# Edge keys stored first, x and the weights loaded after the matrix is cleared, window 0 ahead of the mixer's pieces

## The chip, the cores and the metric

One core of one Trainium2 chip. The metric is the device time of the whole program in microseconds (us), the median of several executions.

## The reference, cut to what matters

Two graph layers over 3125 nodes of 256 features and 53125 edges. In each, a graph convolution and a linear-attention mixer ("mix") read the same normalised x; an expert layer follows.

```python
xn = _layernorm(x)
x = x + gnn0(xn, edge_weight, src, dst) + mix0(xn)      # gnn0: three sparse products
x = x + moe0(_layernorm(x))
xn = _layernorm(x)
x = x + gnn1(xn, edge_index) + mix1(xn)                 # gnn1: two, by edge counts
x = x + moe1(_layernorm(x))

def _spmm(edge_weight, edge_row, edge_col, support):    # one of gnn0's products
    msgs = edge_weight[:, None] * support[edge_col]
    return jax.ops.segment_sum(msgs, edge_row, num_segments=N)
```

## The kernel before

The sparse products run as dense ones: GpSimd clears a matrix of cells in DRAM (`weight_cells`, 25 strips of 1.6 MB, and one spare strip), and then adds every edge's weight to its cell by indirect DMAs of 128 edges each. Edges go in 26 windows of 2048 (16 columns of 128). Since two edges of one window may have one cell, DVE first matches the window's keys (cell numbers) against the whole window's keys, which SP stores to DRAM and loads back broadcast to all partitions (`match`); DVE builds one-hot matrices (`spread`), and TensorE and ScalarE sum the weights of equal keys (`pair_sums`). GpSimd takes a window when its sums are there, the matrix is clear and the window before has landed; a second run over all windows then fills `count_cells`, which SP clears strip by strip. Between the matches and spreads, DVE, TensorE and ScalarE run the pieces of mixer 0 (`layer0`), one piece ahead of each match and each spread. When the weight run ends, SP streams the cells in and TensorE does the products (L740); the expert layer's slots wait for the count run.

Of the kernel before, what the change touches and what calls it, by code (L numbers as in the profile page):

```python
# [15 lines left out]
NT = N // TP  # L16
# [3 lines left out]
P = 128  # L20
CH = 416
WC = 16
NW = CH // WC
# [38 lines left out]
def advance(steps, n=1):  # L62
    for _ in range(n):
        next(steps, None)


def program(nc, a, out):
    with ExitStack() as ctx:
        def sb(name, shape, dt=F32):
            return ctx.enter_context(nc.sbuf_tensor(name, shape, dt))  # L70
# [3 lines left out]
        def S(name):  # L74
            if name not in sems:
                sems[name] = ctx.enter_context(nc.semaphore(name))
            return sems[name]

        def dram(name, shape, dt=F32):
            return nc.dram_tensor(name, shape, dt, kind="Internal").ap()  # L80
# [43 lines left out]
        rows, at = {}, {"L0": 0, "L1": 0}  # L124
# [18 lines left out]
        key = sb("key", [P, CH])  # L143
# [23 lines left out]
        key_row = [big[:, at_acc + k * WC * P:at_acc + (k + 1) * WC * P] for k in range(2)]  # L167
# [18 lines left out]
        def bank(b, n=1):  # L186
            return ps[:, b * 512:(b + n) * 512]
# [27 lines left out]
        Zd = dram("zero_strip", [P, STRIP])  # L215
        Kd = dram("keys", [NW, P, WC])
        Xs = dram("slot_rows", [MB * P, D])
        Ys = dram("slot_results", [MB * P, D])
        strip_of = {n: t[0:CELLS, :].rearrange("(m p x) o -> m p (x o)", m=NT, p=P) for n, t in (("w", Aw), ("c", Ac))}
# [20 lines left out]
        def _(sp):  # L240
            sp.dma_start(edge[0].bitcast(I32), a["src"]).then_inc(S("edges_in"), 16)
            sp.dma_start(edge[1].bitcast(I32), a["dst"]).then_inc(S("edges_in"), 16)
            sp.dma_start(wts[:, :], a["edge_weight"]).then_inc(S("edges_in"), 16)
            xr = a["x"].rearrange("(t p) f -> p t f", p=TP)
            for lo, hi in ((0, 112), (112, TP)):
                sp.dma_start(X[lo:hi, :, :], xr[lo:hi, :, :]).then_inc(S("x_in"), 16)
# [7 lines left out]
            sp.dma_start(row_store[:, :], a["L0_rows"].partition_broadcast(P)).then_inc(S("L0_weights"), 16)  # L254
            sp.dma_start(cols[:, :], a["L0_cols"]).then_inc(S("L0_weights"), 16)

            sp.wait_ge(S("keys"), 1)
            sp.dma_start(Kd.rearrange("w p j -> p w j"), key[:, :].rearrange("p (w j) -> p w j", w=NW)).then_inc(S("keys_out"), 16)
            sp.wait_ge(S("keys_out"), 16)
            for w in range(NW):  # L260
                if w >= 2:
                    sp.wait_ge(S("matched"), w - 1)
                sp.dma_start(key_row[w % 2], Kd[w, :, :].rearrange("p j -> (p j)").partition_broadcast(P)).then_inc(S(f"rows{w % 2}"), 16)
                if w == 2:
                    sp.wait_ge(S("zero_w"), 16 * (NT + 1))
                if w >= 2:
                    sp.dma_start(strip_of["c"][w - 2], Zd).then_inc(S("zero_c"), 16)
            sp.dma_start(strip_of["c"][NW - 2], Zd).then_inc(S("zero_c"), 16)

            def chunks(h):  # L270
# [115 lines left out]
        def _(act):  # L386
            A = nc.scalar

            def ln_std(p, i, mem):

                act.wait_ge(S(p + "_var"), i + 1)
                A.activation(ln_mem[mem][2][:, :], ln_mem[mem][1][:, :, 1], ACT.Sqrt, bias=eps[0:TP, :]).then_inc(S(p + "_std"), 1)
# [6 lines left out]
            def mix1(L, i):  # L399

                q = i + (0 if L == "L0" else NB)
                to = H if L == "L0" else ACC
                transposed("m1_tr", q, "m1_aT")
                yield
                yield
                act.wait_ge(S("m1_head"), q + 1)
                if L == "L0" and i == 2:
                    act.wait_ge(S("zero_w"), 16 * (NT + 1))
                A.activation(tiles(to, i)[:, 0:4, 0:D], halves(5)[:, 0:4, :], ACT.Copy).then_inc(S("m1_head_out"), 1)
                act.wait_ge(S("m1_min"), q + 1)  # L410
                A.activation(r5, b5, ACT.Exp).then_inc(S("m1_exp"), 1)
                yield
                act.wait_ge(S("m1_tail"), q + 1)
                A.activation(tiles(to, i)[:, 4:5, 0:D], halves(5)[:, 0:1, :], ACT.Copy).then_inc(S("support"), 1)
                yield
                yield

            def mix2(L, i):
                q = i + (0 if L == "L0" else NB)
                transposed("m2_tr", q, "m2_aT")  # L420
                yield
                act.wait_ge(S("m2_q"), q + 1)
                for k in range(2):
                    if L == "L0":
                        ins = A.activation(pT[:, k, :, :], strips[:, k, :, :], ACT.Relu, bias=cols[:, k:k + 1])
                    else:
                        ins = A.activation(pT[:, k, :, :], strips[:, k, :, :], ACT.Relu)
                ins.then_inc(S("m2_relu"), 1)
                yield
                act.wait_ge(S("m2_min"), q + 1)  # L430
                A.activation(bT, bT, ACT.Exp).then_inc(S("m2_exp"), 1)
                yield
                if L == "L0":
                    transposed("m2_ttr", i, "m2_tT")
                yield
                yield
                ln_std("m2a", q, "mix")
                transposed("m2_x1tr", q, "m2_x1T")
                yield
                fn, h0 = FN[L], (0 if L == "L0" else FN["L0"] * NB)  # L440
                for f in range(fn):
                    act.wait_ge(S("m2_hp"), i * fn + h0 + f + 1)
                    A.activation(hT[:, f, :, :], pair(f % 2), ACT.Relu if L == "L0" else ACT.Gelu,
                                 bias=cols[:, 2 + f:3 + f]).then_inc(S("m2_h"), 1)
                yield
                yield
                ln_std("m2b", q, "mix")
                yield

            def pair_sums(w):  # L450
                act.wait_ge(S("hot_used"), 2 * w + 2)
                c = slice(w * WC, (w + 1) * WC)
                A.activation(wts[:, c], bank(7)[:, 0:WC], ACT.Copy)
                A.activation(cnt[:, c], bank(7)[:, WC:2 * WC], ACT.Copy).then_inc(S("pair_sums"), 1)

            def layer0():
                for i in range(NB):
                    ln_std("norm", i, "mix")
                    yield
                for i in range(NB):  # L460
                    yield from mix1("L0", i)
                yield
                for i in range(NB):
                    yield from mix2("L0", i)

            act.wait_ge(S("constants"), NCONST)
            act.wait_ge(S("L0_weights"), 16 * 9)
            steps = layer0()
            for x, w in PIECES:
                advance(steps)  # L470
                if x == "A" and w:
                    pair_sums(w - 1)
            pair_sums(NW - 1)
            for _ in steps:
                pass
# [69 lines left out]
            steps = iter(())  # L545
            for m in range(NT):
# [4 lines left out]
                if m % BT == 0:  # L551
                    steps = mix2("L1", m // BT)
# [35 lines left out]
        def _(pe):  # L588
# [107 lines left out]
            def pair_sums(w):  # L696
                if w:
                    pe.wait_ge(S("pair_sums"), w)
                for k in range(2):
                    pe.wait_ge(S("hot"), 2 * w + k + 1)  # L700
                    for j in range(HALF):
                        ins = T.matmul(bank(7)[:, 0:2 * WC], hot[k][:, j, :], owc[w % 2][:, k * HALF + j, :],  # L702
                                       start=(k == 0 and j == 0), stop=(k == 1 and j == HALF - 1))
                    ins.then_inc(S("hot_used"), 1)

            def layer0():
                for i in range(NB):
                    yield
                for i in range(NB):
                    yield from mix1("L0", i)  # L710
                pe.wait_ge(S("m2_kvbd"), 1)
                yield
                for i in range(NB):
                    yield from mix2("L0", i)

            pe.wait_ge(S("constants"), NCONST)
            pe.wait_ge(S("L0_weights"), 16 * 9)
            steps = layer0()
            for x, w in PIECES:
                advance(steps)  # L720
                if x == "A" and w:
                    pair_sums(w - 1)
            pair_sums(NW - 1)
            for _ in steps:
                pass
# [183 lines left out]
        def _(dve):  # L909
# [203 lines left out]

            steps = layer0()
            for x, w in PIECES:
                advance(steps)
                if x == "A":
                    match(w)
                else:
                    spread(w)  # L1120
# [142 lines left out]
            for i in range(NB):  # L1263
                steps = mix2("L1", i)
# [104 lines left out]
```

## Time and profile before

| what | value |
| --- | --- |
| time, median of 3 runs | 3538.57 us (3529.68 to 3548.34) |
| profiled execution | 3549.21 us |
| its span | 3547.2 us |
| GpSimd busy | 1497.8 us, 42% of the span |
| TensorE busy (matmul) | 2674.8 us, 75% |
| chain that ended last: GpSimd's adds, weight and count run (L355) | 18% and 17% |
| weight run, first and last add | 154.7 and 1043.3 us |
| count run, first and last add | 1045.2 and 1913.7 us |
| waits of the weight run for a window to land (L355), 23 times, in all | 68.4 us |
| DMA, mean of 20 to 100 us | 425 to 427 GB/s, all engines busy |

A busy share is an average over stages with different limits. Here the start (0 to 155 us) is full of DMA and has almost no computation; then GpSimd's adds run without a pause to 1915 us, and TensorE's products beside them from 1046 us. The chain of waits names what released each step, followed back from the last instruction.

### The profile page before, as it was taken

To read this page: it belongs to the slowest core of one execution; us is meant where nothing else is said; L and a number is where in the kernel's file an instruction comes from. 1 tells how busy PE (TensorE), PEld (TensorE's weight loads), DVE (VectorE), ACT (ScalarE), POOL (GpSimd) and SP (SyncE) were. 2 spreads that over 40 slices of the span, in tenths; PEclk is the share of its full clock that TensorE was granted. 3 is DMA by queue.
4 is the path that set the end of the run, shared out by engine and by line. 5 is a ranking of instruction groups with operands and counts; after the bars stand their busy time and mean duration, and the time that the engine had idled before them with its cause. 6 is when DMAs were issued, how large, how long until landed. Compare 5 with 4: busy or idle time off the path is not lost.

```text
span 3547.2 us, 32199 instructions
## 1 busy us (share of the span) xinstructions
PE 2674.8 (75%) x12586; PEld 2253.6 (64%) x12586; DVE 983.2 (28%) x2301; ACT 437.0 (12%) x782; POOL 1497.8 (42%) x1040
## 2 busy tenths in 40 slices
PE   0288677766219999999992388835499989999698
PEld 0177655555218888888882377734388877777475
DVE  0577654422200000000112000034411214544334
ACT  0011111111000000000000133211101111122122
POOL 2276687777777777777777411160000000000000
PEclk9986577677659999999995699966799999999799
DMA  9765444222236666666665588830054423333000
GB/s 397 259 203 155 120 90 108 1 1 1 30 43 148 149 151 147 151 150 146 140 141 126 194 296 282 287 92 10 11 152 132 138 86 103 104 102 91 27 15 22
DMA packets 244466, 443.40 MB, mean 125 GB/s; under 512 B 145218, under 2 KB 172064, under 8 KB 228312
## 3 DMA queue, kind: packets, MB, share of 16 engines
q1 hardware_dynamic: 104728, 377.77, 33.4%
q0 software_dynamic: 139616, 63.91, 13.8%
q8 instruction: 88, 1.44, 0.2%
q14 instruction: 34, 0.28, 0.0%
HBM read 380.71 MB, written 109.14 MB: 138 GB/s over the span
## 4 chain that ended last, share of the span: by engine, by line
POOL 37%; PE 28%; issue 11%; DMA 10%; DVE 9%; SPq 3%; ACT 1%; POOLq 0%; DVEq 0%; ACTq 0%
POOL weight_cells L355 18%; POOL count_cells L355 17%; PE PS L740 10%; PE PS L613 4%; DMA count_cells<-cnt,addr 3%; DMA hid<-slot_rows 3%; PE PS L786 3%; PE PS L601 3%; DMA weight_cells<-wts,addr 3%; PE PS L890 2%; PE PS L794 2%; POOL slot_rows L367 2%; SPq L250 1%; DVE stats_mix L916 1%; SPq L254 1%
## 5 line engine op out<-in xcount | busy, mean ns | idle before, releaser
L740 PE MATMUL PS<-big,hid 125*125 125x256 f32 (+1 forms) x6250 | 1365.5, 380 | 144.8 <-DMA hid<-weight_cells 138.6
L740 PEld LDWEIGHTS PS<-big,hid 125*125 125x125 f32 x6250 | 1171.8, 188 | 325.6 <-issue 144.0
L355 POOL DMA_INDIRECT weight_cells<-wts,addr x416 | 675.0, 1623 | 350.5 <-issue 146.7
L355 POOL DMA_INDIRECT count_cells<-cnt,addr x416 | 644.8, 1550 | 225.6 <-issue 142.8
L702 PE MATMUL PS<-hid,big 128*128 128x32 f32 x832 | 142.6, 343 | 186.3 <-DVE big L1079 181.2
L702 PEld LDWEIGHTS PS<-hid,big 128*128 128x128 f32 x832 | 143.3, 270 | 188.5 <-issue 182.3
L952 DVE TENSOR_TENSOR X<-X,big 125x1280 f32<-125x1280 f32 x20 | 29.9, 1493 | 649.7 <-ACT big L483 642.8
L376 POOL DMA_DIRECT2D slot_results<-hid x64 | 34.5, 540 | 292.8 <-DVE hid L1208 292.8
L786 PE MATMUL PS<-hid,big 128*128 128x128 f32 x1024 | 142.4, 298 | 2.0
L777 PE MATMUL PS<-ident,hid 128*128 128x128 f32 x128 | 27.0, 295 | 151.2 <-DMA hid<-slot_rows 151.2
L786 PEld LDWEIGHTS PS<-hid,big 128*128 128x128 f32 x1024 | 134.0, 211 | 9.7 <-issue 9.6
L594 PE MATMUL PS<-ident,XN 125*128 125x125 f32 x250 | 45.0, 347 | 118.8 <-DVE XN L938 74.5
L1208 DVE TENSOR_TENSOR hid<-PS,b 128x256 f32<-128x256 f32 x64 | 27.2, 425 | 382.8 <-PE PS L794 382.8
L613 PE MATMUL PS<-aT,w_L_w 128*128 128x500 f32 (+1 forms) x400 | 119.6, 461 | 5.2 <-ACT aT L397 5.2
L777 PEld LDWEIGHTS PS<-ident,hid 128*128 128x128 f32 x128 | 15.7, 147 | 168.2 <-DMA hid<-slot_rows 108.4
L794 PE MATMUL PS<-big,hid 128*128 128x256 f32 x512 | 121.0, 379 | 0.0
L1055 DVE FIND_INDEX8 hid<-key,big 128x8 uint32<-128x2048 f32 x52 | 118.2, 2285 | 0.0
L594 PEld LDWEIGHTS PS<-ident,XN 125*128 125x128 f32 x250 | 39.6, 188 | 122.7 <-DVE XN L938 75.8
L613 PEld LDWEIGHTS PS<-aT,w_L_w 128*128 128x128 f32 x400 | 66.9, 206 | 58.9 <-issue 51.8
L483 ACT ACTIVATE big<-PS 125x256 f32<-125x256 f32 x50 | 19.2, 385 | 657.4 <-PE PS L740 657.4
L794 PEld LDWEIGHTS PS<-big,hid 128*128 128x128 f32 x512 | 92.7, 191 | 10.0
L397 ACT ACTIVATE aT<-PS 128x1250 f32<-128x1250 f32 x45 | 54.5, 1211 | 353.8 <-PE PS L594 353.8
(228 smaller groups left out, 2751.6 us busy)
## 6 DMA issues: line engine op xcount, KB each, us to landing
hid<-weight_cells SPq DMA_DIRECT2D x150, 500.0 KB, 3.6
big<-in_L_experts SPq DMA_DIRECT2D x66, 1026.0 KB, 5.6
hid<-count_cells SPq DMA_DIRECT2D x100, 500.0 KB, 3.5
hid<-weight_cells SPq DMA_DIRECT2D x75, 562.5 KB, 3.8
weight_cells<-big POOLq DMA_DIRECT2D x25, 1562.5 KB, 53.5
count_cells<-zero_strip SPq DMA_DIRECT2D x25, 1562.5 KB
hid<-count_cells SPq DMA_DIRECT2D x50, 562.5 KB, 3.6
big<-keys SPq DMA_DIRECT2D x26, 1024.0 KB, 4.7
```

What stands on the lines that cost most here:

```text
L355: g.indirect_dma_start(to, bass.IndirectOffsetOnAxis(ap=addr[:, j:j + 1], axis=0), value[:, j:j + 1], None, compute_op=ALU.add).then_inc(S ...
L367: g.indirect_dma_start(Xs, bass.IndirectOffsetOnAxis(ap=pos[:, j, t:t + 1], axis=0), XN[:, t, :], None).then_inc(S("slots_filled"), 16)
L397: A.activation(aT[:, :, :, :], strips, ACT.Copy).then_inc(S(to), 1)
L594: ins = T.transpose(strips[:, k, s, :], src[:, s, k * P:(k + 1) * P], ident[0:TP, 0:TP])
L601: ins = T.matmul(out_(s), aT[:, k, s, :], w[:, k, 0:n], start=(k == 0), stop=(k == 1))
L613: ins = T.matmul(dst, w[:, k, f * P:(f + 1) * P], src[:, k, s:s + n, :], start=(k == 0), stop=(k == 1))
L702: ins = T.matmul(bank(7)[:, 0:2 * WC], hot[k][:, j, :], owc[w % 2][:, k * HALF + j, :], start=(k == 0 and j == 0), stop=(k == 1 and j == H ...
L740: ins = T.matmul(bank(HB0 + q % HBN)[0:TP, 0:n], ring(k % RING, CHW)[0:TP, (d - lo) * TP:(d - lo + 1) * TP], HOP_IN[h][:, d, 0:n], start=( ...
L786: ins = T.matmul(bank(2 * s + 1)[:, f * P:(f + 1) * P], wexp[:, s, k * F + f * P:k * F + (f + 1) * P], xTb[:, s, k, :], start=(k == 0), st ...
L794: ins = T.matmul(bank(2 * s)[:, 2 * P:4 * P], hTb[:, s, f, :], wexp[:, s, 2 * F + f * D:2 * F + (f + 1) * D], start=(f == 0), stop=(f == 3))
L890: ins = T.matmul(halves(0)[:, s, :], hT[:, 4 * j + f, s, :], wexp[:, j, 2 * F + f * D:2 * F + (f + 1) * D], start=(f == 0), stop=(f == 3))
L1055: ins = V.max_index(first_i[:, h * 8:h * 8 + 8].bitcast(U32), kw[:, h * 8:h * 8 + 8], key_row[w % 2])
```

## The change

SP stores the keys as soon as they are there and loads the key rows of windows 0 and 1; it then waits for the whole clearing and only then loads x, the weights, the bias rows and the columns. Keys of window 2 and on, and the clearing of `count_cells`, follow as before. On DVE, TensorE and ScalarE the pieces of the mixer start with window 1: match and spread of window 0 have none ahead of them, the sums of a window precede the mixer's piece, and the waits for the weights move into the first piece.

```diff
--- before.py
+++ after.py
@@ -241,6 +241,16 @@
             sp.dma_start(edge[0].bitcast(I32), a["src"]).then_inc(S("edges_in"), 16)
             sp.dma_start(edge[1].bitcast(I32), a["dst"]).then_inc(S("edges_in"), 16)
             sp.dma_start(wts[:, :], a["edge_weight"]).then_inc(S("edges_in"), 16)
+            sp.wait_ge(S("keys"), 1)
+            sp.dma_start(Kd.rearrange("w p j -> p w j"), key[:, :].rearrange("p (w j) -> p w j", w=NW)).then_inc(S("keys_out"), 16)
+            sp.wait_ge(S("keys_out"), 16)
+
+            def window_keys(w):
+                sp.dma_start(key_row[w % 2], Kd[w, :, :].rearrange("p j -> (p j)").partition_broadcast(P)).then_inc(S(f"rows{w % 2}"), 16)
+
+            window_keys(0)
+            window_keys(1)
+            sp.wait_ge(S("zero_w"), 16 * (NT + 1))
             xr = a["x"].rearrange("(t p) f -> p t f", p=TP)
             for lo, hi in ((0, 112), (112, TP)):
                 sp.dma_start(X[lo:hi, :, :], xr[lo:hi, :, :]).then_inc(S("x_in"), 16)
@@ -254,17 +264,10 @@
             sp.dma_start(row_store[:, :], a["L0_rows"].partition_broadcast(P)).then_inc(S("L0_weights"), 16)
             sp.dma_start(cols[:, :], a["L0_cols"]).then_inc(S("L0_weights"), 16)
 
-            sp.wait_ge(S("keys"), 1)
-            sp.dma_start(Kd.rearrange("w p j -> p w j"), key[:, :].rearrange("p (w j) -> p w j", w=NW)).then_inc(S("keys_out"), 16)
-            sp.wait_ge(S("keys_out"), 16)
-            for w in range(NW):
-                if w >= 2:
-                    sp.wait_ge(S("matched"), w - 1)
-                sp.dma_start(key_row[w % 2], Kd[w, :, :].rearrange("p j -> (p j)").partition_broadcast(P)).then_inc(S(f"rows{w % 2}"), 16)
-                if w == 2:
-                    sp.wait_ge(S("zero_w"), 16 * (NT + 1))
-                if w >= 2:
-                    sp.dma_start(strip_of["c"][w - 2], Zd).then_inc(S("zero_c"), 16)
+            for w in range(2, NW):
+                sp.wait_ge(S("matched"), w - 1)
+                window_keys(w)
+                sp.dma_start(strip_of["c"][w - 2], Zd).then_inc(S("zero_c"), 16)
             sp.dma_start(strip_of["c"][NW - 2], Zd).then_inc(S("zero_c"), 16)
 
             def chunks(h):
@@ -454,6 +457,7 @@
                 A.activation(cnt[:, c], bank(7)[:, WC:2 * WC], ACT.Copy).then_inc(S("pair_sums"), 1)
 
             def layer0():
+                act.wait_ge(S("L0_weights"), 16 * 9)
                 for i in range(NB):
                     ln_std("norm", i, "mix")
                     yield
@@ -464,12 +468,12 @@
                     yield from mix2("L0", i)
 
             act.wait_ge(S("constants"), NCONST)
-            act.wait_ge(S("L0_weights"), 16 * 9)
             steps = layer0()
             for x, w in PIECES:
-                advance(steps)
                 if x == "A" and w:
                     pair_sums(w - 1)
+                if w:
+                    advance(steps)
             pair_sums(NW - 1)
             for _ in steps:
                 pass
@@ -704,6 +708,7 @@
                     ins.then_inc(S("hot_used"), 1)
 
             def layer0():
+                pe.wait_ge(S("L0_weights"), 16 * 9)
                 for i in range(NB):
                     yield
                 for i in range(NB):
@@ -714,12 +719,12 @@
                     yield from mix2("L0", i)
 
             pe.wait_ge(S("constants"), NCONST)
-            pe.wait_ge(S("L0_weights"), 16 * 9)
             steps = layer0()
             for x, w in PIECES:
-                advance(steps)
                 if x == "A" and w:
                     pair_sums(w - 1)
+                if w:
+                    advance(steps)
             pair_sums(NW - 1)
             for _ in steps:
                 pass
@@ -1113,7 +1118,8 @@
 
             steps = layer0()
             for x, w in PIECES:
-                advance(steps)
+                if w:
+                    advance(steps)
                 if x == "A":
                     match(w)
                 else:
```

## Rows read from the trace of the kernel before

**Rows 1.** Timeline, start; start us, us, engine, line, operation [idle before, releaser].

```profile
10.99 0.59 DVE L1094 TENSOR_TENSOR key<-big 128x416 f32<-128x416 f32 x1
...
18.79 0.53 POOL L344 DMA_DIRECT2D zero_strip<-big  x1
...
28.07 7.15 SPq L250 DMA_DIRECT2D w_L_wq<-in_L_wq  x1
...
109.68 3.56 SPq L258 DMA_DIRECT2D keys<-key  x1
...
126.98 0.27 DVE L982 MEMSET kvacc<- 128x258 f32 x1 [114.77 <-DMA cols<-in_L_cols]
...
154.72 1.66 POOL L355 DMA_INDIRECT weight_cells<-wts,addr  x1 [135.40 <-ACT cnt L454]
...
191.68 1.93 POOL L355 DMA_INDIRECT weight_cells<-wts,addr  x1 [5.76 <-issue]
```

**Rows 2.** DMA view, 0 to 160 us; KB each, us to landing.

```profile
zero_strip<-big POOLq DMA_DIRECT2D x1, 1562.5 KB, 103.0
```

## The prediction

> The time is set by GpSimd's two serial runs of indirect adds. The products start when the weight run ends, and the count run follows on the same engine. So the question is how much earlier the windows of 16 adds run.
>
> Before, window 0 starts at 154.7 us [rows 1], and nothing but order holds it there: the keys are computed at 11.6 us, but SP reaches their store only at 109.7 us, behind x and the weights, and DVE runs a mixer piece before the match [rows 1]. The clearing itself lands at 18.8 + 103 = 122 us [rows 2].
>
> After, the clearing shares its DMA engines with about 2.3 MB of keys and key rows, in place of 8.1 MB of x and weights; at 425 GB/s that is 14 us less, an estimate: it ends near 108 us. The store is 26*128 pieces of 64 bytes. Beside the clearing SP got rid of 256 rows of a weight in 7.15 us [rows 1], 0.45 us for each of an engine's 16; for 208 pieces an engine that is 93 us at most, and I estimate 50 to 90 us, likeliest 65. Rows then land near 85 us and the sums of window 0 near 102 us. Window 0 then starts near 110 us, 45 us earlier.
>
> Window 1 does not keep all of that. x and the weights now start at 108 us; 8.1 MB take 20 to 30 us, so they land near 135 us. DVE runs a mixer piece before match 1, and from the landed weights to the first add it took 127.0 to 154.7, 27.7 us [rows 1]. Window 1 then starts at 163 us instead of 191.7 us [rows 1]: 29 us earlier. GpSimd's own pace, 191.7 - 154.7 = 37 us a window [rows 1], would allow 147 us, so the weights decide. From there GpSimd is the slower side, and both runs, with all behind them, move by 29 us: 3538.6 - 29 = 3510 us.
>
> The strongest way to no gain or worse: the key store crawls beside the clearing and lands after it, near 125 us, x and weights queue behind it, window 1 starts at about 192 us or later, and the heavier traffic under the first adds costs some more, giving 3545 us.
>
> Predicted 3510 us, range 3494 to 3532; faster by over 0.5% 0.74, within 0.5% 0.21, slower 0.05.

## The result, and the profile after

The changed kernel takes 3551.94 us (median of 22 runs, 3543.57 to 3562.99) against 3542.27 us before (22 runs): ratio 1.0032, 95% interval 1.0023 to 1.0041. It is slower, by 10 us; 3510 us was forecast.

The page after, part 4 and the first groups of part 5 (columns as on the page before). The chain now runs for 37% of the span on TensorE and 14% on DVE (28% and 9% before) and for 26% on GpSimd (37% before); GpSimd's weight run has fallen from 18% to 7%.

```profile
PE 37%; POOL 26%; DVE 14%; issue 9%; DMA 8%; another core or an unknown queue 3%; ACT 2%; SPq 1%; POOLq 0%; DVEq 0%; ACTq 0%
POOL count_cells L358 17%; PE PS L745 10%; POOL weight_cells L358 7%; PE PS L605 5%; PE PS L617 5%; PE PS L706 4%; DMA hid<-slot_rows 3%; DMA count_cells<-cnt,addr 3%; PE PS L791 3%; PE PS L895 2%; PE PS L799 2%; POOL slot_rows L370 2%; DVE
...
L745 PE MATMUL PS<-big,hid 125*125 125x256 f32 (+1 forms) x6250 | 1365.5, 380 | 32.1 <-DMA hid<-weight_cells 26.1
...
L358 POOL DMA_INDIRECT weight_cells<-wts,addr x416 | 668.2, 1606 | 355.9 <-ACT cnt L457 144.5
```

The timeline after, start (start us, us, engine, line, operation, idle before and its releaser), with the lines that answer to [rows 1]. The keys' store is now issued at 11.2 us, and SP gets on only at 107.3 us.

```profile
10.57 0.59 DVE L1099 TENSOR_TENSOR key<-big 128x416 f32<-128x416 f32 x1
...
11.20 0.39 SPq L245 DMA_DIRECT2D keys<-key  x1
...
18.90 0.53 POOL L347 DMA_DIRECT2D zero_strip<-big  x1
107.31 1.02 SPq L249 DMA_DIRECT2D big<-keys  x2
...
113.44 0.09 DVE L1060 MATCH_VALUE_LOAD hid<-key,big 128x8 f32 x1 [101.32 <-DMA big<-keys]
...
131.61 1.66 POOL L358 DMA_INDIRECT weight_cells<-wts,addr  x1 [112.17 <-ACT cnt L457]
...
148.13 0.27 DVE L987 MEMSET kvacc<- 128x258 f32 x1 [25.02 <-DMA cols<-in_L_cols]
...
175.25 1.54 POOL L358 DMA_INDIRECT weight_cells<-wts,addr  x1 [14.09 <-ACT cnt L457]
```

The DMA view after, 0 to 160 us, which answers to [rows 2]: the clearing lands at 18.9 + 91.1 = 110 us (122 us before), and the store of 208 KB takes 96.1 us beside it.

```profile
zero_strip<-big POOLq DMA_DIRECT2D x1, 1562.5 KB, 91.1
...
keys<-key SPq DMA_DIRECT2D x1, 208.0 KB, 96.1
```

So window 0 starts 23 us earlier (131.6 against 154.7) and window 1 16 us earlier (175.3 against 191.7). Of this nothing is left at the end. The table gives the marks on the way, from each trace's timeline; the slot rows (the rows that GpSimd writes to the expert layer's slots) need both the slot tables and the whole count run. The trace of the kernel before is of an execution of 3549.2 us, slower than all of its 22 timed runs; that of the changed kernel (3552.2 us) is at its median. So the last marks differ by 3.6 us, as the two spans do (3547.2 and 3550.4 us), and not by the 10 us of the medians.

| mark, us | before | after | difference |
| --- | --- | --- | --- |
| first add of window 0 | 154.7 | 131.6 | -23.1 |
| first add of window 1 | 191.7 | 175.3 | -16.4 |
| sums of the last window (ScalarE) | 665.3 | 758.3 | +93.0 |
| mixer 0 ended (DVE goes on to the bias) | 923.2 | 1039.1 | +115.9 |
| last weight add | 1043.3 | 1040.8 | -2.5 |
| SP issues the first strip of the products | 1046.3 | 1049.6 | +3.3 |
| first matmul of the products | 1050.5 | 1053.9 | +3.4 |
| slot tables ready (DVE) | 1911.0 | 1914.6 | +3.6 |
| last count add | 1913.7 | 1917.2 | +3.5 |
| first slot row | 1915.5 | 1919.1 | +3.6 |

Two things went wrong at once: the mixer ends 116 us later, at the very moment at which the products could start, and GpSimd's run gave back 14 of the 16 us of its lead between window 1 and the last weight add.

Why the mixer is later is seen where DVE waits for the same mixer piece before and after. Before (timeline, 240 to 268 us), TensorE takes the piece's matmuls (L601) first and the 32 matmuls of the sums (L702) behind them; DVE waits 3.82 us.

```profile
251.04 5.15 PE L601 MATMUL PS<-w_L_gnn_w,aT 128*125 128x256 f32 x16 [1.30 <-ACT aT L397]
...
256.02 8.80 PE L601 MATMUL PS<-w_L_wkv,aT 128*125 128x256 f32 x40
...
264.66 3.74 PE L702 MATMUL PS<-hid,big 128*128 128x32 f32 x30
264.93 1.56 DVE L967 TENSOR_TENSOR hid<-PS,row_store 125x640 f32<-125x640 f32 x2 [3.82 <-PE PS L601]
```

After (timeline, 304 to 332 us), TensorE waits for the one-hot matrices, takes the sums (L706, 7.01 us) and only then the piece (L605); DVE waits 13.04 us.

```profile
308.41 7.01 PE L706 MATMUL PS<-hid,big 128*128 128x32 f32 x32 [7.40 <-DVE big L1084]
...
315.23 5.41 PE L605 MATMUL PS<-w_L_gnn_w,aT 128*125 128x256 f32 x16
...
320.47 8.80 PE L605 MATMUL PS<-w_L_wkv,aT 128*125 128x256 f32 x40
...
329.37 1.56 DVE L972 TENSOR_TENSOR hid<-PS,row_store 125x640 f32<-125x640 f32 x2 [13.04 <-PE PS L605]
```

The waits of DVE from 150 to 1045 us, before and then after (us in total, times, longest us), show which pieces pay: above all those of the mixer's first half (`hid`) and of its norms (`rstd_mix`, whose square roots ScalarE now takes behind its part of the sums). The later piece that DVE had to wait for in any case (`r`) pays nothing.

```profile
DVE r L1025 <- PE PS L601: 54.4, 5, 15.2
DVE hid L967 <- PE PS L601: 31.8, 5, 11.2
...
DVE rstd_mix L933 <- ACT std_mix L392: 1.1, 3, 0.4
```

```profile
DVE hid L972 <- PE PS L605: 67.8, 5, 14.2
DVE r L1030 <- PE PS L605: 51.7, 5, 11.9
...
DVE rstd_mix L938 <- ACT std_mix L395: 21.9, 7, 6.0
```

The waits of TensorE in the same stretch, before and then after. Before the change the sums rarely waited for the one-hot matrices of their window; now they do so 19 times, with TensorE's mixer piece held up behind them (38.6 us of it is the one wait of window 1, for x and the weights).

```profile
PE PS L702 <- DVE big L1079: 34.7, 4, 14.9
```

```profile
PE PS L706 <- DVE big L1084: 170.5, 19, 38.6
```

The end of the mixer after (timeline, 1028 to 1062 us). SP reloads the weight tiles for layer 1 as soon as the mixer is out of them (L260), and only then takes the strips of the products (L280); before, this reload lay 120 us ahead of the products. The last weight add, issued at 1040.8 us, lands 8.8 us later, at 1049.6 us; it took 3.0 us before (1043.3 to 1046.3).

```profile
1037.56 1.49 DVE L957 TENSOR_TENSOR X<-X,a 125x1280 f32<-125x1280 f32 x1
...
1039.08 0.39 SPq L260 DMA_DIRECT2D w_L_gnn_w<-in_L_gnn_w  x1
...
1049.61 11.47 SPq L280 DMA_DIRECT2D hid<-weight_cells  x6
...
1053.91 8.33 PE L745 MATMUL PS<-big,hid 125*125 125x256 f32 x25 [26.12 <-DMA hid<-weight_cells]
```

GpSimd's loss is clearest in window 14 after (timeline, 636 to 688 us). Two matches fall into it. At the first one's key rows and clearing strip (L249, L270) the issue of the adds pauses for 7 us; behind the second one's key rows and the last two strips (L249, L270, L271) GpSimd waits 12.1 us for its last adds to land. The profile puts that wait down to ScalarE (`cnt`), whose sums for the next window had long been done (457 us); from 669 to 681 us the DMA engines were fully busy (354 GB/s) with these transfers. The window took 637.2 to 685.5, 48 us; windows after the last match take 33 us.

```profile
637.24 1.54 POOL L358 DMA_INDIRECT weight_cells<-wts,addr  x1 [2.15 <-DMA weight_cells<-wts,addr]
...
638.43 0.33 SPq L249 DMA_DIRECT2D big<-keys  x1
...
638.80 0.47 SPq L270 DMA_DIRECT2D count_cells<-zero_strip  x1
...
647.59 1.57 POOL L358 DMA_INDIRECT weight_cells<-wts,addr  x1 [6.97 <-issue]
...
669.67 0.33 SPq L249 DMA_DIRECT2D big<-keys  x1
...
670.04 0.47 SPq L270 DMA_DIRECT2D count_cells<-zero_strip  x1
...
670.55 0.59 SPq L271 DMA_DIRECT2D count_cells<-zero_strip  x1
...
685.52 1.54 POOL L358 DMA_INDIRECT weight_cells<-wts,addr  x1 [12.09 <-ACT cnt L457]
```

### The profile page after: what moved, and what is told of

It reads as the page before. It is cut to its first block, busy times and chain, and to the rows that moved or that the text cites. A ratio compares the mean times of both kernels' runs of the same rounds, so it can differ in the third digit from the quotient of the medians.

```text
span 3550.4 us, 32200 instructions
## 1 busy us (share of the span) xinstructions
PE 2711.3 (76%) x12586; PEld 2281.7 (64%) x12586; DVE 982.9 (28%) x2301; ACT 438.5 (12%) x783; POOL 1495.9 (42%) x1040
## 4 chain that ended last, share of the span: by engine, by line
PE 37%; POOL 26%; DVE 14%; issue 9%; DMA 8%; another core or an unknown queue 3%; ACT 2%; SPq 1%; POOLq 0%; DVEq 0%; ACTq 0%
POOL count_cells L358 17%; PE PS L745 10%; POOL weight_cells L358 7%; PE PS L605 5%; PE PS L617 5%; PE PS L706 4%; DMA hid<-slot_rows 3%; DMA count_cells<-cnt,addr 3%; PE PS L791 3%; PE PS L895 2%; PE PS L799 2%; POOL slot_rows L370 2%; DVE hid L1060 1%; DVE stats_mix L921 1%
## 5 line engine op out<-in xcount | busy, mean ns | idle before, releaser
L706 PE MATMUL PS<-hid,big 128*128 128x32 f32 x832 | 171.6, 385 | 292.6 <-DVE big L1084 292.6
L706 PEld LDWEIGHTS PS<-hid,big 128*128 128x128 f32 x832 | 169.5, 315 | 299.2 <-issue 299.0
L791 PEld LDWEIGHTS PS<-hid,big 128*128 128x128 f32 x1024 | 128.4, 204 | 9.8 <-issue 9.7
L1039 DVE TENSOR_TENSOR r<-PS,row_store 125x1280 f32<-125x1280 f32 x10 | 14.9, 1491 | 302.7 <-PE PS L625 302.7
```

The costliest lines, as they stand in the source:

```text
L791: ins = T.matmul(bank(2 * s + 1)[:, f * P:(f + 1) * P], wexp[:, s, k * F + f * P:k * F + (f + 1) * P], xTb[:, s, k, :], start=(k == 0), st ...
```

## The experiments

All ratios are against the kernel before, run on the same chip in the same job. The first three were run together, with a median of 3541.84 us before; the last three together, with 3536.06 us before.

### 1. The changed kernel with the old order of sums and mixer pieces

```diff
             for x, w in PIECES:          # TensorE and ScalarE
+                if w > 1:
+                    advance(steps)
                 if x == "A" and w:
                     pair_sums(w - 1)
-                if w:
+                if w == 1:
                     advance(steps)
```

> The changed kernel with one thing put back: from window 2 on, TensorE and ScalarE run a piece of the mixer ahead of the sums of the window before, as they did before the change. The early key store, the late loads and the sums of window 0 ahead of the mixer stay. Theory (the order): DVE waits in its mixer pieces for TensorE's piece, which now stands behind 32 matmuls of sums; that stretches the matching phase by about 94 us, ends the mixer at 1039 us instead of 924 us, puts the reload of the weights into the start of the products, and makes GpSimd's adds slower for longer. Then this run has its last window's sums near 690 us, the mixer's end near 945 us, window 1 at 175 us as in the changed kernel, the last weight add near 1025 us and a time of 3518 to 3530 us. Rival (the start): what GpSimd gained was lost because of the late loads and their traffic, whatever the order; then the last weight add stays near 1040 us and the time near 3545 us.

Measured: 3538.95 us, ratio 0.9992 (0.9978 to 1.0007). In its trace the sums of the last window are done at 665.0 us, the mixer ends at 944.1 us (945 us expected), window 1 starts at 175.6 us as in the changed kernel, the last weight add is at 1030.9 us. The waits of TensorE (150 to 1045 us) for the one-hot matrices fall from 170.5 us to 80.9 us, half of it (39.0 us) the one wait of window 1, for x and the weights:

```profile
PE PS L749 <- DMA hid<-weight_cells: 105.3, 1, 105.3
PE PS L708 <- DVE big L1088: 80.9, 7, 39.0
```

The order is the cause of the loss: without it the kernel is 13 us faster than the changed one (3538.95 against 3551.94 us). Where it is lost shows when the same instruction of DVE is looked up in both traces: at the fifth wait for `hid` the changed kernel is already 61 us behind (430.9 against 369.6 us), of 93 us at the end of the matching. But 3539 us is above the 3518 to 3530 us expected: what is left of the change gains 3 us, with an interval from 8 us faster to 2 us slower.

### 2. The kernel before with the order alone

```diff
             for x, w in PIECES:          # TensorE and ScalarE
-                advance(steps)
                 if x == "A" and w:
                     pair_sums(w - 1)
+                advance(steps)
```

> The kernel before with the order change alone: TensorE and ScalarE run the sums of the window before ahead of the mixer's piece; SP, DVE and the waits for the weights are as before. Theory (the order): last window's sums near 740 us instead of 665 us, mixer's end near 1020 us instead of 924 us; the first add stays at 155 us; the weight run gets 10 to 20 us longer, so 3550 to 3562 us. Rival (the start): the order costs the mixer nothing that GpSimd sees; the weight run stays at 890 us and the time at 3542 us.

Measured: 3553.33 us, ratio 1.0035 (1.0022 to 1.0047). The sums of the last window are done at 767.9 us, the mixer ends at 1025.0 us, the first add is at 156.2 us and the last weight add at 1050.7 us. The order alone makes the whole measured loss (11 us here, 10 us with the rest of the change). But it does so on another path: the mixer ends 26 us ahead of the last weight add and holds nothing up. GpSimd's run is slower instead, 894.5 us from its first to its last add against 888.6 us, and the first slot row is at 1922.5 us against 1915.5 us. Its waits of TensorE (150 to 1045 us) look like those of the changed kernel:

```profile
PE PS L702 <- DVE big L1079: 133.1, 18, 20.3
```

### 3. The changed kernel with the reload behind the first product's strips

```diff
             sp.wait_ge(S("m2_out"), NB)
+            sp.wait_ge(S("cells_w"), 16 * CH)
+            chunks(0)
             load_mats("L1", [m for m in MATS if m.startswith("L1") and m != "L1_wr"])
             # (cut: the loads of the bias rows and of the columns, unchanged)
-            sp.wait_ge(S("cells_w"), 16 * CH)
-            for h in range(3):
+            for h in range(1, 3):
                 chunks(h)
```

> The changed kernel with the reload of the weight tiles for layer 1 moved from the mixer's end (ahead of the first product's strips) to behind the strips of the first product. Theory: from GpSimd's last weight add to SP's first strip it takes 3.0 us in the kernel before and 8.8 us in the changed one, since the reload's 3 MB are issued 2 us ahead of the last add; then this falls to about 3 us and the time by about 6 us, to 3546 us. Rival: the last add's own landing is slow for another reason, and the time stays at 3552 us.

Measured: 3551.61 us, ratio 1.0020 (1.0004 to 1.0035): no change of the time against 3551.94 us. The mechanism is there: from the last weight add (1040.4 us) to the first strip it takes 4.3 us, the first matmul stands at 1048.8 us, and the slot tables are ready at 1908.3 us, 6 us earlier than in the changed kernel. But the last count add is at 1918.4 us, and the slot rows need it too (first slot row 1920.2 us). So the reload before the products is not what holds the end as long as GpSimd is late as well.

Its trace also repeats the changed kernel's window 14 (timeline, GpSimd, 636 to 690 us): it starts at 637.0 us, the issue pauses for 7.18 us, and window 15 waits again:

```profile
685.11 1.54 POOL L359 DMA_INDIRECT weight_cells<-wts,addr  x1 [12.00 <-ACT cnt L458]
```

### 4. The kernel before with the strips of count_cells issued by GpSimd

In this one and the next two, SP's strips of `count_cells` are dropped from the matching loop and stand at the start of GpSimd's windows:

```diff
                     if w:
                         pool.wait_ge(S(done), 16 * WC * w)
+                    if done == "cells_w" and w < NT:
+                        pool.dma_start(strip_of["c"][w], Zd).then_inc(S("zero_c"), 16)
```

> The kernel before with one thing moved: the 25 clearing strips of count_cells are issued by GpSimd, one at the start of each window of the weight run (from window 0 on), instead of by SP at each match. Theory (bursts): in the kernel before each match sets off a burst of about 8 us of full DMA (key rows and a strip); where it falls on the landing of a window's last adds, or fills GpSimd's queue, the weight run waits. At a window's start a strip hides behind the issue of the adds, and windows take the 33 us that they take after the last match. Then the weight run falls from 890 us to about 865 us and the time to about 3517 us. Rival: the strips cost the adds the same wherever they stand, the weight run stays near 890 us and the time near 3542 us.

Measured: 3529.62 us, ratio 0.9982 (0.9970 to 0.9994). The weight run goes from 154.6 us to its last add at 1025.3 us, 871 us against 889 us in the kernel before; the first slot row is at 1893.4 us. The direction is the one expected, the gain in time 6 us instead of 25. The traced execution was the fastest of the twelve (3519.6 us), so its marks flatter the end.

### 5. The changed kernel with the strips by GpSimd

> The changed kernel with its strips of count_cells issued by GpSimd in the same way. Theory (bursts): what the order change costs GpSimd is where the bursts of the later matches fall; with the strips fixed to the windows' starts the 16 us by which window 1 starts earlier reach the end, and this runs about 16 us faster than the kernel before with the same move, near 3501 us, with no loss against the run that has the old order and the same move. Rival (the order itself): the mixer that ends 95 us later costs GpSimd some 12 us wherever the strips are, and this stays 10 us slower than the kernel before with the same move.

Measured: 3548.78 us, ratio 1.0036 (1.0023 to 1.0049). This run separates the two losses. GpSimd gets all its lead back and more: last weight add at 1005.4 us, last count add at 1870.3 us, 47 us earlier than in the changed kernel. The time hardly follows (against the kernel before, 1.0036 here and 1.0032 without the move), since the mixer still ends at 1038.8 us and holds the products. The traced execution was the fastest of the seven by 10 us (3538.4 us). Its timeline, 1028 to 1062 us and 1905 to 1921 us:

```profile
1038.83 0.38 SPq L260 DMA_DIRECT2D w_L_gnn_w<-in_L_gnn_w  x1
...
1043.61 17.83 SPq L278 DMA_DIRECT2D hid<-weight_cells  x7
...
1051.38 10.79 PE L745 MATMUL PS<-big,hid 125*125 125x256 f32 x39 [23.85 <-DMA hid<-weight_cells]
```

```profile
1910.91 0.20 DVE L1206 CAST block_e<-big 125x64 int32<-125x64 f32 x1
1912.16 1.23 POOL L370 DMA_INDIRECT slot_rows<-XN,pos  x1 [40.32 <-DVEq L1207]
```

GpSimd stands for 40.32 us before the first slot row and waits for DVE's slot tables, which come 860 us after the products' first matmul (1911.1 - 1051.4), as they do before (1911.0 - 1050.5). The expectation that this run would be 16 us faster than the last one (experiment 4) failed: it is 19 us slower (3548.78 against 3529.62 us). The rival had the direction and half of the size (10 us), but not the path: the loss comes by way of the mixer's end and not of the adds.

### 6. The old order in the changed kernel, and the strips by GpSimd

> The changed kernel with the old order from window 2 on (a mixer piece ahead of the sums), and its strips of count_cells issued by GpSimd in the same way. Theory (bursts): within 3 us of the changed kernel with the same move, and about 16 us faster than the kernel before with the same move, near 3501 us. Rival (the order itself): 12 us faster than the changed kernel with the same move, as it was without the move (3539 against 3552 us).

Measured: 3523.66 us, ratio 0.9961 (0.9946 to 0.9976). The mixer ends at 947.8 us, the last weight add is at 1023.2 us, the slot tables are ready at 1891.2 us. With the strips out of the way the order costs 25 us (3548.78 against 3523.66 us), twice the rival's 12: the more GpSimd gains, the more the mixer's late end takes back. The early store, the late loads and the early window 0 gain 6 us here (3523.66 against 3529.62 us in experiment 4), with intervals against the kernel before that overlap (0.9946 to 0.9976 and 0.9970 to 0.9994). In the traces window 1 starts 11 us earlier than in experiment 4 (180.2 against 191.4 us), but the last weight add is only 2 us earlier (1023.2 against 1025.3 us). So with the strips out of the way, too, most of the head start goes within the weight run when the order is the old one. In experiment 5, with the new order, it did not (1005.4 us). Why was not tested.

## Why the prediction was wrong

It said that the start would be 29 us shorter and that this shift would pass to the end, 3510 us. The time rose by 10 us, to 3552 us. The main cause of the loss is a part of the change that the prediction put at nothing without a reason: TensorE and ScalarE now take the sums of a window ahead of the mixer's piece in all windows, not only in the first. With that order put back, and the rest of the change left in, the kernel takes 3539 us instead of 3552; put alone into the kernel before, it takes 3553 us instead of 3542. The rest of the change, against the same kernel before, gives 0.9992 (0.9978 to 1.0007), which may be a small gain or none. So the order explains the loss, but not the whole miss. Of the 42 us between 3510 and 3552 us, roughly 13 are the order, 13 are a head start that was 16 us at window 1 and not 29, 4 are the kernel before, which took 3542 us and not 3539, and about 13 are a head start of 16 us of which the medians show 3; that last part stays open.

How the order costs it. DVE runs one mixer piece ahead of each match and each spread, and the piece waits for TensorE's part of it. Before, TensorE did that part first and the 32 matmuls of the sums after it. Now the sums stand in front, and they wait for the one-hot matrices that DVE has just made; DVE idles, and the next match is late. For the same piece of the mixer's first half DVE waited 3.8 us before and 13.0 us after, 31.8 and 67.8 us in all five times; for the norms' square roots, which ScalarE now takes behind the sums as well, 1.1 and 21.9 us in all. The matching phase ends at 758 us instead of 665 us, the mixer at 1039 us instead of 923 us. Of these 116 us, 21 are the later weights (DVE's first mixer work at 148.1 us against 127.0 us, and 944 us for the mixer's end with the old order and the late weights); the remaining 95 us are the order.

Point by point:

- The clearing was said to end near 108 us. It ended at 110 us. In part this was luck: 2.1 MB of key rows were counted beside the clearing, and they came only behind it. With the 0.2 MB of the store alone the same working gives 103 us.
- The key store was put at 50 to 90 us, likeliest 65, with rows near 85 us and the sums of window 0 near 102 us. The store took 96.1 us, the rows were there at 113.4 us and the sums at 130.6 us. The clearing had been done for 20 us by then, so window 0 started at 131.6 us and not at 110 us. The upper bound from one weight's issue time (93 us) was about the measured size; the estimate went below it without a row for it. The 26 * 128 pieces of 64 bytes needed 96.1 us beside the clearing and 19.2 us when issued 12 us before its end. The Trainium skill says in "DMA: Bandwidth & Descriptors", section "Queues, rings and completion order", that each DMA engine takes turns between its queues packet by packet; the trace agrees in so far as 0.2 MB were held up for most of the clearing's time, and no run here shows the turns themselves.
- x and the weights were said to take 20 to 30 us from the clearing's end and to land near 135 us. They landed at 148.1 us, 38 us after it: SP's issue of x and of the weights ran from 110.0 to 138.2 us.
- From the landed weights to window 1's first add 27.7 us were said; it was 148.1 to 175.3, 27.1 us. So window 1 came 16 us earlier and not 29 us.
- "From there GpSimd is the slower side, and both runs, with all behind them, move by 29 us": this is the step that failed. It took the pace of the windows as fixed and the mixer as free, and so put the new order of the sums and the mixer pieces at 0 us; it measured 13 us (3552 against 3539 us with the order put back). Two paths lead to the slot rows, GpSimd's two runs and, from the mixer's end or the last weight add on, the three products, and before the change they meet within 3 us of each other (slot tables 1911.0 us, last count add 1913.7 us). The mixer's end had 120 us of slack ahead of the products, and the change used up 116 of it. What was left went to the reload of the weight tiles: the products cannot start before about 1051 us, mixer's end 1039 us and 12 us of reload and first strip, however early GpSimd is. That is shown by the changed kernel with its clearing strips moved to the starts of GpSimd's windows: GpSimd was done with the count run at 1870.3 us, stood idle for 40.3 us, and the kernel took 3548.8 us. It is not the only way that the order costs time: put alone into the kernel before, it left the mixer's end (1025 us) 26 us ahead of the last weight add (1051 us), and the kernel still took 11 us more, with GpSimd's weight run 6 us longer. And with the reload moved behind the first product's strips the changed kernel stayed at 3551.6 us, since its last count add (1918.4 us) was as late as without that move (1917.2 us).
- GpSimd itself lost 14 of its 16 us between window 1 and the last weight add. The later matches send their key rows and strips into windows that had been free of them (the last strips go out at 670.6 us and not at 578.0 us), and where such a burst met the landing of a window's last adds GpSimd waited up to 12 us. With the order put back it lost 4 us (window 1 at 175.6 against 191.7 us, last weight add at 1030.9 against 1043.3 us); with the strips at the windows' starts the changed kernel had its last weight add at 1005.4 us, 35 us earlier. So the strips' place is shown to matter by a run; that the key rows have a share is not shown. The 14 us rest on one trace of the kernel before, of a slow execution.
- The way to no gain that the prediction named, a store that lands behind the clearing and holds window 1 until 192 us, was half right on the store (107 us) and not what made the loss.

What stays open: with the old order, window 1 starts 16 us earlier than before, but the medians show 3 us (interval 8 us faster to 2 us slower), and 6 us with the strips moved. The one traced execution of each had 17 us between them (spans 3530.5 and 3547.2 us), each near an end of what its kernel shows (3531 to 3555 us and 3528 to 3553 us). Of these 17 us, 12.5 are there at the first slot row (1903.0 and 1915.5 us). Behind the first slot row the eight traced executions took between 1624 and 1637 us, most of the difference within the expert layer: from SP's first load of an expert's weights to GpSimd's last store of its results they took between 316 and 330 us. So a part of the spread between executions lies there, and marks from one trace each cannot settle a gain of a few us. Where the rest of the head start goes is not shown.

## What to carry to other kernels

When pieces of two programs are interleaved on several engines, the order of the pieces on each engine is a pipeline of its own: swapping two pieces on the engine that feeds the other can stretch every round, about 4 us a round here on the mean of 25 rounds, most of it at pieces that had hardly been waited for before. Before a head start is passed on to the end, list every path that meets there with its slack; here a second path had 3 us at the meeting point and 120 us at its gate. A store of many small pieces (96 us here for 208 KB) should not be put beside a long clearing when something waits for it.

## What the runs showed of the hardware

- The store of 208 KB in 3328 pieces of 64 bytes took 96.1 us beside a clearing that kept all DMA engines busy, and 19.2 us when it was issued 12 us before the clearing's end.
- GpSimd's indirect adds lose time beside others' transfers at two places: at the landing of a window's last adds (up to 12.1 us in the changed kernel; the 21 waits that the profile puts down to it took 3.4 us on the mean) and in pauses of the issue (up to 5.8 us before and 7.0 us after). Clearing strips of 1.6 MB issued at a window's start, before its 16 adds, cost almost nothing: windows 1 to 25 of the changed kernel took 33.1 us each with them ((1007.2 - 180.7) / 25) and 34.7 us without the move ((1043.8 - 175.3) / 25); its windows behind the last match took 33 us with no strip at all.
- The 32 matmuls of a window's sums took 7.01 us at a granted clock of 0.50 (the level of 1.2 GHz; 308.5 to 315 us in the changed kernel, after TensorE had stood idle for 7.4 us) and 3.81 us at 0.98 (nearly all of it at 2.4 GHz; 244 to 247.3 us in the kernel before, right behind other matmuls).
- Two executions of nearly the same program (the changed kernel, and the same with the reload of the weight tiles behind the first product's strips) had the starts of GpSimd's windows within 3 us of each other all through the weight run, those of windows 14 and 15 within 0.5 us and the 12 us wait between them included, while their times differed by 6 us in the end (3552.2 and 3558.7 us).
